# Bucket loop of a GNN kernel: the transposed selection laid out by pairs of tiles

## The chip, the cores and the metric

The kernel runs on one core of one Trainium2 chip (trn2). The metric is the device time of one execution in microseconds (us), lower is better. Times of the kernel before are a median of 3 runs.

## The reference, cut to what matters

```python
h = h @ W_in + b_in                                    # 6250 nodes, 64 -> 128 features
def layer(hc, p):                                      # 4 layers
    m = jnp.concatenate([hc[row], hc[col]], axis=1)    # 206250 edges
    m = jax.nn.silu(m @ w1 + b1)
    m = jax.nn.silu(m @ w2 + b2)                       # 64 values for each edge
    agg = jax.ops.segment_sum(m, row, num_segments=N)
    z = jnp.concatenate([hc, agg], axis=1)
    z = jax.nn.silu(z @ m1 + c1)
    z = z @ m2 + c2
    return (hc + z, None)
return layernorm(x + h @ W_out + b_out)
```

The edges are the pairs (src, dst). `row` is the node that receives the sum and whose row is gathered for the first half of the input; `col` is the other end.

## The kernel before, in words

**The sort.** A first stage, once in an execution, sorts the edges by the node that receives. The 6250 nodes are cut into NB = 50 buckets of 125. Each bucket gets BTS = 36 tiles of 128 slots, one edge for each slot. For each slot the tables `src_rows_d` and `dst_rows_d` in DRAM hold the number of the edge's row in a table of 128 rows, and `recv[slot, bucket, tile]`, bf16 in SBUF with the slot on the partition, holds the local number of the receiving node. At the end of this stage VectorE makes `lane1_t`, a constant: 1, 2, ... 128, each value repeated TPQ = 8 times in a row (L761 and L762).

**The bucket loop.** Each of the 4 layers then runs over 25 pairs of buckets, written as a hardware loop. A bucket is five units of work (`UNITS`): one of 4 tiles and four of 8 tiles. Five engines run the same sequence of units, each with a lag of its own:

- SyncE loads the row numbers of unit n, broadcast over all partitions (`ids_bc`).
- VectorE compares them with the partition's number into `pick` (L824, unit n), a selection matrix whose columns are the slots.
- TensorE gathers and sums the rows of both ends by matmuls with `rows` and `tab_b` as the stationary operands and `pick` as the moving one (`before_silu`, unit n).
- ScalarE applies SiLU (L1006), TensorE multiplies by the second weights, as `s1` times `w2_sb` in float32 (`second`, unit n-1), after one matmul of `ones_b` with `b2_parts` that lays the bias into PSUM. ScalarE applies SiLU again (L1016) and makes the first bf16 part of the result (L1020).
- VectorE makes the second and third bf16 parts (L849, L852, L854; unit n-3), so that the three parts, 192 columns for each tile, carry the float32 value.
- VectorE makes the transposed selection `pick_t` of unit n-3 (L832): for each slot (partition), node lane p and tile t it is 1 where `recv` equals p + 1.
- TensorE sums the messages into the nodes (`sums`, unit n-3): for each of the unit's tiles a matmul with the 128 columns of `pick_t` for this tile as the stationary operand and the 192 columns of `msg3` as the moving one, all accumulated in `agg_ps`. VectorE reduces the three parts at a bucket's end (L842).

All matmuls are issued by one helper (L1051), so rows of the trace tell them apart by the tiles that they name: `psum<-msg,pick_t` are those of `sums`, `psum<-pick,rows` and `psum<-pick,tab_b` those of `before_silu`, `psum<-b_parts,ones_b` and `psum<-w_sb,s` those of `second`. A matmul is two instructions: LDWEIGHTS brings the stationary operand into the array, MATMUL streams the moving one.

The order of TensorE's work within a unit is `before_silu(n)`, `sums(n-3)`, `second(n-1)`. At the head of `sums` TensorE waits for two semaphores, one for `pick_t` and one for the third part of the messages; the second of them is carried by the first LDWEIGHTS itself:

```python
pe.wait_ge(pick_t_ready[s], cnt + 1)
pe.wait_ge(msg3_ready[s], cnt + 1)
...
    last = mm(agg_ps[:, b, 0:3 * EH], pick_t[:, s, :, t], ...
```

VectorE's order within a unit is L824 (unit n), L832 (n-3), L842 at a bucket's end, then L849, L852, L854 (n-3). L849 waits for ScalarE's L1020.

`pick_t` is laid out as `[P, 2, P, TPQ]` in bf16: two buffers, 128 node lanes, 8 tiles innermost. The stationary operand of tile t is `pick_t[:, s, :, t]`, so its 128 columns lie 8 elements or 16 bytes apart.

Of the kernel before, what the change touches and what calls it, by code (L numbers as in the profile page):

```python
# [5 lines left out]
BF16 = mybir.dt.bfloat16  # L6
I32 = mybir.dt.int32
ALU = mybir.AluOpType
# [6 lines left out]
P = 128  # L15
TPQ = 8
PPQ = TPQ // 2
# [4 lines left out]
def done(n):  # L22


    return n + 1
# [7 lines left out]
def build_gnn(nc, x, src, dst, W_in, b_in, eW1, eb1, eW2, eb2, nW1, nb1, nW2, nb2, W_out, b_out, out):  # L33
    N, F = x.shape
    E = src.shape[0]
    H = W_in.shape[1]
    L, _, EH = eW1.shape
    assert H == P and EH * 2 == P and F == EH

# [37 lines left out]
    UNITS = [(0, 4)] + [(u, TPQ) for u in range(4, BTS, TPQ)]  # L77
    NU = len(UNITS)
    assert sum(n for _, n in UNITS) == BTS and CS + 2 < 200
    QW = 6  # L80
    NW = NQ // QW
# [28 lines left out]
    with ExitStack() as ctx:  # L110
        def sb(name, shape, dt, c=ctx):
            return c.enter_context(nc.sbuf_tensor(name, shape, dt))

        def sem(name, n=0):
            if n:
                return [ctx.enter_context(nc.semaphore(f"{name}{k}")) for k in range(n)]
            return ctx.enter_context(nc.semaphore(name))
# [5 lines left out]
        part = sb("part", [P, 1], F32)  # L123
        part1 = sb("part1", [P, 1], F32)
        lane = sb("lane", [P, P], F32)
        lane1_t = sb("lane1_t", [P, P, TPQ], BF16)
        pick3 = sb("pick3", [P, 3], F32)


# [22 lines left out]
        recv = sb("recv", [P, NB, BTS], BF16)  # L152
# [86 lines left out]
        tab_f = tab_work[:, 0:2 * GT * P].rearrange("p (s t c) -> p s t c", s=2, c=P)  # L239
        tab_r1 = tab_work[:, 2 * GT * P:3 * GT * P].rearrange("p (s t c) -> p s t c", s=2, c=EH)  # L240
        win_r1 = tab_work[:, 3 * GT * P:3 * GT * P + 2 * QW * EH].rearrange("p (s q c) -> p s q c", s=2, c=EH)
        pick_t = sb("pick_t", [P, 2, P, TPQ], BF16)
        rows = sb("rows", [P, 2, 3, EH], BF16)
        spill_at = sb("spill_at", [P, 2], I32)
        spill_g = sb("spill_g", [P, 2, EH], F32)
# [20 lines left out]
        agg_ps = psum[:, 4:6, :]  # L266
# [41 lines left out]
        ids_in, pick_ready, pick_t_ready = sem("ids_in", 2), sem("pick_ready", 2), sem("pick_t_ready", 2)  # L308
# [23 lines left out]
        def unit(i, n):  # L332

            return (i, n) if n >= 0 else (i - 1, n + 2 * NU)
# [25 lines left out]
        def bc(ap, shape, *dims):  # L360
            for d in dims:
                ap = ap.unsqueeze(d)
            return ap.to_broadcast(shape)
# [176 lines left out]
        def _(v):  # L540
            V = nc.vector
# [4 lines left out]
            def step(ins):  # L546

                n_seq[0] += 1
                ins.then_inc(seq, 1)
                v.wait_ge(seq, n_seq[0])  # L550
# [133 lines left out]
            for q in range(NQ):  # L684
                b = (q + LEAD) // BG - 1
# [39 lines left out]
            k = P  # L725
# [32 lines left out]
                v.wait_ge(scattered, DMA * (j + 1))  # L758
                v.sem_inc(turn, 1)
            v.wait_ge(rows_out, 2 * DMA)  # L760
            step(V.tensor_copy(lane1_t[:, :, :], bc(lane[:, :], [P, P, TPQ], 2)))  # L761
            step(V.tensor_scalar(lane1_t[:, :, :], lane1_t[:, :, :], 1.0, None, ALU.add))  # L762
            step(V.memset(tab_a[:, NB:NB + 2, :, :], 0.0))
            v.sem_inc(sorted_, 1)
# [2 lines left out]
            for l, pair, odd in layers(v):  # L767
# [17 lines left out]
                for g in range(NG + 1):  # L785
                    if g < NG:
                        s, n = g % 2, l * NG + g
# [6 lines left out]
                    if g:  # L794
                        s, n, at = (g - 1) % 2, l * NG + g - 1, slice((g - 1) * GT, g * GT)
# [5 lines left out]
                for w in range(NW):  # L801
                    s, at = w % 2, slice(w * QW, (w + 1) * QW)
# [6 lines left out]
                def cells(i, n, first=False, last=False):  # L809
                    if not last:  # L810

                        b, (u, tiles) = n // NU, UNITS[n % NU]
                        s, cnt = n % 2, l * SU + i * NU + n // 2
                        v.wait_ge(ids_in[s], 2 * DMA * (cnt + 1))
                        if not (first and n < NU):

                            i5, n5 = unit(i, n - NU)
                            v.wait_ge(pre_ready[n5 % 2], done(l * SU + i5 * NU + n5 // 2 + 1))
                        elif n == 2:

                            v.wait_ge(tab_done, (l + 1) * NTAB)
                            for k in range(2):
                                v.wait_ge(table_out[k], DMA * NG * (l + 1))
                        V.tensor_scalar(pick[:, n % NU, :, 0:tiles * P], ids_bc[:, s, :, 0:tiles * P], part1[:, 0:1], None,  # L824
                                        ALU.is_equal).then_inc(pick_ready[s], 1)
                    if not (first and n < 3) and not (last and n > 2):

                        i3, n3 = unit(i, n - 3)
                        b, (u, tiles) = n3 // NU, UNITS[n3 % NU]
                        s, cnt = n3 % 2, l * SU + i3 * NU + n3 // 2  # L830
                        v.wait_ge(agg_ready[s], done(cnt))
                        V.tensor_tensor(pick_t[:, s, :, 0:tiles], lane1_t[:, :, 0:tiles],  # L832
                                        bc(recv[:, bass.ds(2 * i3 + b, 1), u:u + tiles].rearrange("p o t -> p (o t)"),
                                           [P, P, tiles], 1), ALU.is_equal).then_inc(pick_t_ready[s], 1)
                    if not (first and n < 5) and not (last and n > 4):
                        i5, n5 = unit(i, n - 5)
                        if n5 % NU == NU - 1:

                            b = n5 // NU
                            cnt = l * SU + i5 * NU + n5 // 2  # L840
                            v.wait_ge(agg_ready[n5 % 2], done(cnt + 1))
                            V.reduce_sum(agg[:, bass.ds(2 * i5 + b, 1), :].rearrange("p o e -> p (o e)"),  # L842
                                         agg_ps[:, b, 0:3 * EH].rearrange("p (k e) -> p e k", e=EH),
                                         AX.X).then_inc(bucket_out[b], 1)
                    if not (first and n < 3) and not (last and n > 2):
                        i3, n3 = unit(i, n - 3)
                        tiles, s, cnt = UNITS[n3 % NU][1], n3 % 2, l * SU + i3 * NU + n3 // 2
                        v.wait_ge(hi_ready[s], cnt + 1)
                        V.tensor_tensor(msg_r1[:, s, 0:tiles, :], msg[:, s, 0:tiles, :], msg3[:, s, 0:tiles, 0, :],  # L849
                                        ALU.subtract).then_inc(r1_ready[s], 1)  # L850
                        v.wait_ge(r1_ready[s], cnt + 1)
                        V.tensor_copy(msg3[:, s, 0:tiles, 1, :], msg_r1[:, s, 0:tiles, :]).then_inc(mid_ready[s], 1)  # L852
                        v.wait_ge(mid_ready[s], cnt + 1)
                        V.tensor_tensor(msg3[:, s, 0:tiles, 2, :], msg_r1[:, s, 0:tiles, :], msg3[:, s, 0:tiles, 1, :],  # L854
                                        ALU.subtract).then_inc(msg3_ready[s], 1)

                over_units(v, cells, 5)


# [189 lines left out]
        def _(pe):  # L1049
            def mm(o, a, b, start=True, stop=True):  # L1050
                return nc.tensor.matmul(o, a, b, start=start, stop=stop)  # L1051
# [27 lines left out]
            for g in range(NG):  # L1079
                s = g % 2  # L1080
                if g >= 2:
                    pe.wait_ge(h_ready, (g - 1) * GT)
                for i in range(GT):
                    last = mm(xt_ps[s][0:F, i * P:i * P + NT], x_sb[0:NT, g * GT + i, :], ident[0:NT, 0:NT])
                last.then_inc(x_tr, 1)
                pe.wait_ge(x_tr_out, g + 1)
                for i in range(GT):
                    last = mm(grp_ps[s][:, i * P:i * P + NT], W_in_sb[:, :], xT[:, s, i * NT:(i + 1) * NT])
# [51 lines left out]
            for q in range(NQ):  # L1140
                if q == 0:
                    rank(0)
                b = (q + LEAD) // BG - 1
# [9 lines left out]
            for t in range(BTS):  # L1153
                last = mm(psum[:, t // 10, t % 10 * NB:(t % 10 + 1) * NB], slots[0:NB, t * P:(t + 1) * P], ident_b[0:NB, 0:NB])
# [10 lines left out]
            for l, pair, odd in layers(pe):  # L1165
                pe.wait_ge(weights, DMA * N_WEIGHTS * (l + 1))
                for g in range(NG):
# [3 lines left out]
                    for i in range(GT):  # L1171
                        n = g * GT + i
                        last = mm(grp_ps[g % 2][0:NT, i * P:(i + 1) * P], hT[:, n * NT:(n + 1) * NT], w1_sb[:, :])
# [44 lines left out]
                def sums(i, n):  # L1218

                    b, (u, tiles) = n // NU, UNITS[n % NU]  # L1220
                    s, cnt = n % 2, l * SU + i * NU + n // 2
                    pe.wait_ge(pick_t_ready[s], cnt + 1)
                    pe.wait_ge(msg3_ready[s], cnt + 1)
                    if u == 0:
                        pe.wait_ge(bucket_out[b], done(l * NI + i))
                    for m in range(tiles):

                        t = m // 2 + (m % 2) * (tiles // 2)
                        last = mm(agg_ps[:, b, 0:3 * EH], pick_t[:, s, :, t],
                                  msg3[:, s, m, :, :].rearrange("p k e -> p (k e)"),  # L1230
                                  start=u + m == 0, stop=u + m == BTS - 1)
                    last.then_inc(agg_ready[s], 1)
# [33 lines left out]
                for g in range(NG):  # L1266
                    if g >= 2:
                        pe.wait_ge(aggT_ready, l * NG + g - 1)
                    for i in range(GT):
                        last = mm(grp_ps[g % 2][0:EH, i * P:i * P + NT], agg[0:NT, g * GT + i, :], ident[0:NT, 0:NT])  # L1270
# [3 lines left out]
                for k in range(NCH + 1):  # L1274
# [6 lines left out]
                    if k:  # L1281
                        n0, w = CHUNKS[k - 1]
# [5 lines left out]
            for g in range(NG):  # L1288
                if g >= 2:
                    pe.wait_ge(o_out, g - 1)  # L1290
                for i in range(GT):
                    n = g * GT + i
                    last = mm(grp_ps[g % 2][0:NT, i * F:(i + 1) * F], hT[:, n * NT:(n + 1) * NT], W_out_sb[:, :])
# [25 lines left out]
```

## Time and profile before

| what | value |
|---|---|
| median of 3 runs | 4715.37 us (4711.45 to 4717.51) |
| the profiled execution's own time | 4709.57 us |
| its span, first to last instruction | 4707.8 us |
| mean granted TensorE clock over the span | 0.869 of full speed |
| TensorE matmul busy | 4122.5 us (88%) |
| TensorE weight load busy | 3261.7 us (69%) |
| VectorE busy | 3602.5 us (77%) |
| ScalarE busy | 1883.5 us (40%) |

Busy time of an engine is the union of its instructions' records. Matmuls are pipelined, so their records overlap and each record is longer than the time by which the next one is held back; the distance between the starts of two matmuls is the better measure of what one costs. "PEld" are the LDWEIGHTS, "PE" the MATMULs.

### The profile page before, as it was taken

What the parts mean: (1) busy time and instruction counts of PE and PEld (TensorE: products, weight loads), DVE (VectorE), ACT (ScalarE), POOL (GpSimd) and SP (SyncE); (2) the same over time, 40 slices, a digit from 0 to 9 for tenths busy, and PEclk for the clock granted to TensorE, in tenths of its full rate; (3) what the DMA queues carried; (4) which work ended last, traced back from release to release, by engine and by line L of the source; (5) the groups of instructions that cost most, each with busy time, mean ns of one, the idle gap of its engine ahead of it and who ended that gap; (6) DMA issues with size and microseconds to landing.
All of it is one profiled execution on the core that took longest, in us unless ns stands there. A gap on an engine that the chain in (4) does not pass through costs nothing.

```text
span 4707.8 us, 153280 instructions
## 1 busy us (share of the span) xinstructions
PE 4122.5 (88%) x61934; PEld 3261.7 (69%) x61934; DVE 3602.5 (77%) x6196; ACT 1883.5 (40%) x3570; POOL 387.1 (8%) x518
## 2 busy tenths in 40 slices
PE   4799993299999994999999949999999499999994
PEld 4344441288888872888888728888887288888872
DVE  3666667299999972899999728999998289999983
ACT  1000000155555532555555325555554255555540
POOL 1000000100000001000000011000000110000000
PEclk8555555599999996999999969999999699999996
DMA  2000000245455532445555324455553154555531
GB/s 57 1 0 0 1 0 8 69 153 153 152 153 152 152 89 61 148 152 153 152 152 153 94 50 150 152 152 152 152 153 104 44 149 153 152 153 152 153 100 28
DMA packets 408933, 512.61 MB, mean 109 GB/s; under 512 B 141933, under 2 KB 199310, under 8 KB 408718
## 3 DMA queue, kind: packets, MB, share of 16 engines
q1 hardware_dynamic: 396917, 501.52, 36.4%
q0 software_dynamic: 7040, 7.10, 1.1%
q10 hardware_dynamic: 4860, 2.48, 0.2%
q8 instruction: 70, 1.15, 0.1%
q14 instruction: 46, 0.37, 0.0%
HBM read 493.12 MB, written 17.82 MB: 109 GB/s over the span
## 4 chain that ended last, share of the span: by engine, by line
PE 82%; issue 11%; DVE 3%; POOL 1%; DMA 1%; ACTq 1%; ACT 0%; POOLq 0%; DVEq 0%; SPq 0%
PE psum L1051 82%; ACTq L932 1%; POOL tab_a L514 1%; POOL tab_b L519 1%; DMA aggT<-in_x_dram 0%; DVE oh L634 0%; DMA gath<-dst_table,g_idx 0%; DMA spill_g<-dst_table,spill_at 0%; DVE a_i L661 0%; DMA records<-rec,pos_i 0%; DVE osd L666 0%; DVE recv L711 0%; POOL gath L498 0%; ACT xT L951 0%; DVE spill_d L704 0%
## 5 line engine op out<-in xcount | busy, mean ns | idle before, releaser
L1016 ACT ACTIVATE msg<-psum 128x512 f32<-128x512 f32 (+1 forms) x1000 | 554.4, 554 | 1078.6 <-PE psum L1051 1078.6
L1051 PE MATMUL psum<-pick,rows 125*64 125x512 bf16 (+1 forms) x6000 | 779.6, 368 | 217.8 <-ACT rows L997 217.8
L1051 PE MATMUL psum<-w_sb,s 128*128 128x128 f32 x7208 | 969.1, 275 | 1.2 <-ACT s L1033 1.2
L1051 PEld LDWEIGHTS psum<-w_sb,s 128*128 128x128 f32 x7208 | 948.5, 192 | 22.3 <-ACT s L1033 1.6
L1051 PEld LDWEIGHTS psum<-pick,tab_b 128*64 128x64 bf16 x36000 | 840.6, 113 | 164.8 <-issue 1.2
L1051 PE MATMUL psum<-pick,tab_b 128*64 128x80 bf16 (+5 forms) x36000 | 859.0, 199 | 0.0
L1051 PE MATMUL psum<-msg,pick_t 128*128 128x192 bf16 x7200 | 815.9, 254 | 12.0 <-DVE msg L854 12.0
L849 DVE TENSOR_TENSOR msg_r<-msg 128x512 f32<-128x512 f32 (+1 forms) x1000 | 635.9, 636 | 208.8 <-ACT msg L1020 201.9
L824 DVE TENSOR_SCALAR pick<-ids_bc,part 128x2048 bf16<-128x2048 bf16 (+1 forms) x1000 | 700.0, 700 | 45.3 <-DMA ids_bc<-dst_rows_d 41.0
L1006 ACT ACTIVATE s<-psum 128x512 f32<-128x512 f32 (+1 forms) x1000 | 557.8, 558 | 322.8 <-PE psum L1051 322.3
L1051 PEld LDWEIGHTS psum<-msg,pick_t 128*128 128x128 bf16 x7200 | 636.9, 147 | 51.2 <-issue 13.3
L854 DVE TENSOR_TENSOR msg<-msg_r,msg 128x512 bf16<-128x512 f32 (+1 forms) x1000 | 639.0, 639 | 34.4
L832 DVE TENSOR_TENSOR pick_t<-lane_t,recv 128x1024 bf16<-128x1024 bf16 (+1 forms) x1000 | 632.1, 632 | 0.0
L1020 ACT CAST msg<-msg 128x512 bf16<-128x512 f32 (+1 forms) x1000 | 576.3, 576 | 31.7
L1051 PEld LDWEIGHTS psum<-pick,rows 125*64 125x64 bf16 x6000 | 255.8, 109 | 421.7 <-ACT rows L997 219.0
L852 DVE CAST msg<-msg_r 128x512 bf16<-128x512 f32 (+1 forms) x1000 | 400.4, 400 | 34.2
L1051 PE MATMUL psum<-picks,osd 128*128 128x144 bf16 x1620 | 414.2, 428 | 2.1 <-issue 2.1
L1051 PEld LDWEIGHTS psum<-picks,osd 128*128 128x128 bf16 x1620 | 232.1, 143 | 193.5 <-issue 30.4
L1051 PE MATMUL psum<-b_parts,ones_b 128*128 128x512 bf16 (+2 forms) x1004 | 359.1, 358 | 0.0
L507 POOL DMA_INDIRECT spill_g<-dst_table,spill_at x200 | 233.3, 1167 | 164.0 <-POOL spill_at L504 160.6
L504 POOL COPY spill_at<-spill_idx 128x1 int32 (+1 forms) x200 | 36.6, 183 | 2541.7 <-PE psum L1051 2541.7
L965 ACT CAST slots<-psum 128x80 bf16<-128x80 f32 x54 | 12.2, 225 | 573.4 <-PE psum L1051 573.4
(227 smaller groups left out, 2479.5 us busy)
## 6 DMA issues: line engine op xcount, KB each, us to landing
ids_bc<-src_rows_d SPq DMA_DIRECT2D x800, 256.0 KB, 3.1
ids_bc<-dst_rows_d SPq DMA_DIRECT2D x800, 256.0 KB, 3.6
ids_bc<-src_rows_d SPq DMA_DIRECT2D x200, 128.0 KB, 2.7
ids_bc<-dst_rows_d SPq DMA_DIRECT2D x200, 128.0 KB, 3.0
msg<-dst_table SPq DMA_DIRECT2D x216, 32.0 KB, 1.7
src_table<-pick SPq DMA_DIRECT2D x40, 156.2 KB
dst_table<-pick SPq DMA_DIRECT2D x40, 156.2 KB
spill_g<-dst_table,spill_at POOLq DMA_INDIRECT x200, 3.3
```

The source lines that it names most:

```text
L507: G.indirect_dma_start(out=spill_g[:, b, :], out_offset=None, in_=dst_table, in_offset=bass.IndirectOffsetOnAxis(ap=spill_at[:, b:b + 1], ...
L514: G.tensor_tensor(tab_a[0:NT, at, 2, :], tab_r1[0:NT, g % 2, :, :], tab_a[0:NT, at, 1, :], ALU.subtract).then_inc(tab_done, 1)
L519: G.tensor_tensor(tab_b[:, at, 2, :], win_r1[:, w % 2, :, :], tab_b[:, at, 1, :], ALU.subtract).then_inc(tab_done, 1)
L824: V.tensor_scalar(pick[:, n % NU, :, 0:tiles * P], ids_bc[:, s, :, 0:tiles * P], part1[:, 0:1], None, ALU.is_equal).then_inc(pick_ready[s], 1)
L832: V.tensor_tensor(pick_t[:, s, :, 0:tiles], lane1_t[:, :, 0:tiles], bc(recv[:, bass.ds(2 * i3 + b, 1), u:u + tiles].rearrange("p o t -> p ...
L849: V.tensor_tensor(msg_r1[:, s, 0:tiles, :], msg[:, s, 0:tiles, :], msg3[:, s, 0:tiles, 0, :], ALU.subtract).then_inc(r1_ready[s], 1)
L852: V.tensor_copy(msg3[:, s, 0:tiles, 1, :], msg_r1[:, s, 0:tiles, :]).then_inc(mid_ready[s], 1)
L854: V.tensor_tensor(msg3[:, s, 0:tiles, 2, :], msg_r1[:, s, 0:tiles, :], msg3[:, s, 0:tiles, 1, :], ALU.subtract).then_inc(msg3_ready[s], 1)
L1006: A.activation(s1[:, s, 0:tiles // 2 * P], pre_ps[:, s, 0:tiles // 2 * P], ACT.Silu).then_inc(s1_ready[s], 1)
L1016: A.activation(msg[:, s, 0:tiles, :].rearrange("p t e -> p (t e)"), z_ps[:, s, 0:tiles * EH], ACT.Silu).then_inc(msg_set, 1)
L1020: A.copy(msg3[:, s, 0:tiles, 0, :], msg[:, s, 0:tiles, :]).then_inc(hi_ready[s], 1)
L1051: return nc.tensor.matmul(o, a, b, start=start, stop=stop)
```

## The change

`pick_t` becomes `[P, 2, PPQ, P, 2]` with PPQ = 4: two buffers, 4 pairs of tiles, 128 node lanes, 2 tiles of a pair innermost. The stationary operand of tile t is `pick_t[:, s, t // 2, :, t % 2]`, whose 128 columns lie 2 elements or 4 bytes apart. The comparison L832 writes the same number of elements, now in the order pair, lane, tile of the pair; `lane1_t` shrinks to two copies of each value and is read again for each pair, and `recv` is read in pieces of two elements, each repeated over the 128 lanes. No instruction is added, removed or moved on any engine, and no wait changes.

```diff
-        lane1_t = sb("lane1_t", [P, P, TPQ], BF16)
+        lane1_t = sb("lane1_t", [P, P, 2], BF16)
...
-        pick_t = sb("pick_t", [P, 2, P, TPQ], BF16)
+        pick_t = sb("pick_t", [P, 2, PPQ, P, 2], BF16)
...
-            step(V.tensor_copy(lane1_t[:, :, :], bc(lane[:, :], [P, P, TPQ], 2)))
+            step(V.tensor_copy(lane1_t[:, :, :], bc(lane[:, :], [P, P, 2], 2)))
...
-                        V.tensor_tensor(pick_t[:, s, :, 0:tiles], lane1_t[:, :, 0:tiles],
-                                        bc(recv[:, bass.ds(2 * i3 + b, 1), u:u + tiles].rearrange("p o t -> p (o t)"),
-                                           [P, P, tiles], 1), ALU.is_equal).then_inc(pick_t_ready[s], 1)
+                        V.tensor_tensor(pick_t[:, s, 0:tiles // 2, :, :], bc(lane1_t[:, :, :], [P, tiles // 2, P, 2], 1),
+                                        bc(recv[:, bass.ds(2 * i3 + b, 1), u:u + tiles].rearrange("p o (k w) -> p (o k) w", w=2),
+                                           [P, tiles // 2, P, 2], 2), ALU.is_equal).then_inc(pick_t_ready[s], 1)
...
-                        last = mm(agg_ps[:, b, 0:3 * EH], pick_t[:, s, :, t],
+                        last = mm(agg_ps[:, b, 0:3 * EH], pick_t[:, s, t // 2, :, t % 2],
```

## Rows read from the trace of the kernel before

**Rows 1.** Page, part 1: busy us (share of span) xinstructions.

```profile
PE 4122.5 (88%) x61934; PEld 3261.7 (69%) x61934; DVE 3602.5 (77%) x6196; ACT 1883.5 (40%) x3570; POOL 387.1 (8%) x518
```

**Rows 2.** Windows of the bucket loop and of the sort.

```profile
core 0: us, PE busy (x) PEld busy (x) DVE busy (x) ACT busy (x) POOL busy (x), PEclk, DMA share, GB/s
2000.00:2200.00 200.00, 200.00 (x3713) 172.95 (x3710) 182.72 (x332) 109.70 (x205) 17.62 (x26) 1.00 0.51 152
...
250.00:700.00 450.00, 429.91 (x1571) 208.77 (x1570) 300.06 (x397) 19.79 (x86) 0.00 (x0) 0.50 0.00 1
```

**Rows 3.** Timeline of VectorE in the bucket loop: start, length, instruction.

```profile
1997.21 0.35 DVE L842 TENSOR_REDUCE agg<-psum 128x192 f32 x1
...
2005.85 0.69 DVE L854 TENSOR_TENSOR msg<-msg_r,msg 128x512 bf16<-128x512 f32 x1
...
2012.90 0.35 DVE L842 TENSOR_REDUCE agg<-psum 128x192 f32 x1
...
2028.61 0.35 DVE L842 TENSOR_REDUCE agg<-psum 128x192 f32 x1
```

**Rows 4.** Waits in the same 200 us: who for whom, total us, times, longest.

```profile
ACT msg L1016 <- PE psum L1051: 69.6, 64, 1.3
ACT s L1006 <- PE psum L1051: 19.3, 51, 0.7
...
DVE msg_r L849 <- ACT msg L1020: 10.4, 29, 0.5
DVE pick L824 <- DMA ids_bc<-dst_rows_d: 1.1, 2, 0.8
```

**Rows 5.** Groups by form, whole span: the matmuls of `sums` (busy, mean, idle before).

```profile
L1051 PE MATMUL psum<-msg,pick_t 128*128 128x192 bf16 x7200 | 815.9, 254 | 12.0 <-DVE msg L854 12.0
```

**Rows 6.** Tile pick_t, one `sums` group of 8: ns min/median/max.

```profile
L1051 PEld LDWEIGHTS psum<-msg,pick_t x8: 143/144/165, 2007.6 to 2008.2; 128*128 128x128 bf16 x8
L1051 PE MATMUL psum<-msg,pick_t x8: 246/246/304, 2007.6 to 2008.2; 128*128 128x192 bf16 x8
```

**Rows 7.** Timeline of PE, that group: its first 2, first 3 and all 8.

```profile
2007.60 0.39 PE L1051 MATMUL psum<-msg,pick_t 128*128 128x192 bf16 x2
...
2007.60 0.47 PE L1051 MATMUL psum<-msg,pick_t 128*128 128x192 bf16 x3
...
2007.60 0.88 PE L1051 MATMUL psum<-msg,pick_t 128*128 128x192 bf16 x8
```

**Rows 8.** Groups by form, weight loads with 128 columns in bf16, 2000 to 2200 us.

```profile
L1051 PEld LDWEIGHTS psum<-msg,pick_t 128*128 128x128 bf16 x464 | 41.0, 147 | 2.5
...
L1051 PEld LDWEIGHTS psum<-b_parts,ones_b 128*128 128x128 bf16 x64 | 6.3, 98 | 0.0
```

**Rows 9.** Tile rows, head of one `before_silu`; then ones_b: ns min/median/max.

```profile
L1051 PEld LDWEIGHTS psum<-pick,rows x6: 106/109/110, 2009.0 to 2009.2; 125*64 125x64 bf16 x6
L1051 PE MATMUL psum<-pick,rows x4: 379/391/403, 2009.0 to 2009.2; 125*64 125x512 bf16 x4
...
L1051 PE MATMUL psum<-b_parts,ones_b x64: 272/379/380, 2002.1 to 2199.6; 128*128 128x512 bf16 x51, 128*128 128x256 bf16 x13
```

**Rows 10.** Timeline of PE: float32 matmuls of `second`, and a group in the sort.

```profile
2005.10 1.05 PE L1051 MATMUL psum<-w_sb,s 128*128 128x128 f32 x8
...
401.17 7.69 PE L1051 MATMUL psum<-picks,osd 128*128 128x144 bf16 x30
```

**Rows 11.** Groups by form, whole span: VectorE's comparison L832 and L849.

```profile
L849 DVE TENSOR_TENSOR msg_r<-msg 128x512 f32<-128x512 f32 x800 | 552.1, 690 | 185.5 <-ACT msg L1020 178.6
L832 DVE TENSOR_TENSOR pick_t<-lane_t,recv 128x1024 bf16<-128x1024 bf16 x800 | 548.0, 685 | 0.0
...
L832 DVE TENSOR_TENSOR pick_t<-lane_t,recv 128x512 bf16<-128x512 bf16 x200 | 84.1, 420 | 0.0
L849 DVE TENSOR_TENSOR msg_r<-msg 128x256 f32<-128x256 f32 x200 | 83.8, 419 | 23.3 <-ACT msg L1020 23.3
```

**Rows 12.** Timeline of VectorE at the end of the sort.

```profile
832.30 0.69 DVE L761 CAST lane_t<-lane 128x1024 bf16<-128x1024 f32 x1 [4.03 <-DMA records<-rec,pos_i]
833.02 0.43 DVE L762 TENSOR_SCALAR lane_t<-lane_t 128x1024 bf16<-128x1024 bf16 x1
```

## The prediction

> **What bounds the kernel now.** I read the page's busy times first: TensorE's matmuls cover 88% of the span, VectorE 77% [rows 1]. Those are averages over sort and loop, so I went on to the windows. In 200 us of the bucket loop TensorE is busy for all 200 at the full granted clock of 1.00, VectorE for 182.7 [rows 2]. The waits of the same stretch name nobody for whom TensorE waited, while ScalarE and VectorE wait for it: ScalarE directly, VectorE through ScalarE, 10.4 us in L849 [rows 4]. Over the whole span the matmuls of `sums` had only 12.0 us of idle time before them [rows 5]. The loop is bound by TensorE's stream of work.
>
> The period of a bucket comes from L842, which runs once in each: 1997.21, 2012.90, 2028.61, so 15.7 us for one bucket [rows 3]. There are 4 layers x 50 buckets = 200 of them, 3140 us of the 4708. A bucket has one unit of 4 tiles and four of 8, 36 tiles; 200 x 36 is the 7200 matmuls of [rows 5], and 200 x 5 = 1000 groups of `sums`, as L832 confirms with x800 and x200 [rows 11].
>
> **Where a weight load of pick_t costs time.** In one group of eight, the MATMUL records last 246 ns, but the longest is 304 [rows 6]. The timeline shows which: the first two together take 0.39 us, so the second starts 0.39 - 0.246 = 0.144 us after the first; the third comes 0.47 - 0.39 = 0.08 us later; and from the second to the eighth it is (0.88 - 0.39) / 6 = 0.082 us each [rows 7]. So inside a group the matmuls follow at 82 ns, the stream of 192 columns, and the loads of their stationary operands are hidden. At the head nothing hides the load, since the LDWEIGHTS itself carries the wait: the first matmul is held 304 - 246 = 58 ns for it.
>
> That those 58 ns are the load and not a wake-up is shown by the head of `before_silu`, which waits in the same manner and loads 64 neighbouring columns: 403 ns against the 379 ns of a matmul of 512 columns whose load is hidden, 24 ns exposed [rows 9]. Its LDWEIGHTS record is 106 ns, so 82 ns of that record are fixed; in `sums` 143 - 58 = 85 are. The record of a load is then 82 to 85 ns plus the time the array waits. `ones_b` has 128 columns in bf16 as `pick_t` has, but next to each other, and its record is 98 ns [rows 8], so a dense load would hold the array for 98 - 85 = 13 ns. The pitch of 16 bytes costs 45 ns, and it is paid once in a group.
>
> **The change part by part.**
>
> 1. *The load at the head of each `sums` group.* If a pitch of 4 bytes loads like neighbouring columns, the head gets 58 - 13 = 45 ns shorter, 5 x 45 = 225 ns in a bucket, 1000 x 45 ns = **-45.0 us**. All of it lies on TensorE, which sets the period. No row shows a bf16 load at 4 bytes, so the bounds: below, 0, if the pitch makes no difference; above, the whole 58 ns, 58 us. Two rows at other pitches stand between. The matmuls of the sort read their 144 columns 60 bytes apart: (7.69 - 0.428) / 29 = 0.250 us each, 1.74 ns a column [rows 10], where the clock of 0.50 [rows 2] that is 1.2 GHz would need 0.83. The float32 matmuls of `second` read 128 columns 4 bytes apart in (1.05 - 0.275) / 7 = 0.111 us, 0.87 ns a column [rows 10], against 82 / 192 = 0.43 ns for neighbouring bf16. So a wide pitch is slow, and 4 bytes cost at most half of it; halving the 58 ns would give 29 us. I take 45, because the float32 price is just twice the bf16 one, which the wider data explain without the pitch, and because `ones_b` is nearest in kind: a load, bf16, 128 columns.
>    The Trainium skill, Advanced Engine Details and Errata, SBUF Cachelines, says that SBUF has lines of 16 bytes and that two hits on a line are enough for full speed. No row here tests the line itself; by it a pitch of 16 bytes is one hit a line and 4 bytes are four, and the sum would be the 45 us.
>
> 2. *Loads inside a group.* They start with the matmul before them and must be ready 82 ns later; 58 fit. Shortening what is hidden gives 0.
>    The same skill speaks against the change altogether: TensorE: Matmul & The Clock Gate, Part 2, lets TensorE pull LDWEIGHTS ahead of matmuls in flight. For seven of eight loads the trace agrees; were it so at the head too, the sum would be 0, but the 304 ns of [rows 6] show that it isn't.
>
> 3. *The comparison L832.* Same elements, same types; two of its operands are walked differently. Before it takes 685 ns for 1024 elements and 420 for 512 [rows 11], so (685 - 420) / 512 = 0.52 ns an element and 154 fixed. The 512-element form already reads `recv` in rows of four where the other has rows of eight, and shows no price for a row's turn. Rows of two: 0 ns, and if it does cost, VectorE has a cushion: the wait in L849, 10.4 us over 200 / 15.7 = 12.7 buckets, 0.82 us a bucket [rows 4], and the third parts are made well ahead of `sums` (L854 ends at 2006.54 and the matmuls start at 2007.60 [rows 3, 7]). Of the cushion the faster TensorE takes 0.225.
>
> 4. *The constant.* L761 and L762 write 256 in place of 1024 elements, at the end of the sort where every engine waits for VectorE: 0.69 + 0.43 us [rows 12]. A quarter of what lies above 0.154 us each leaves 0.29 + 0.22: **-0.6 us**.
>
> Sum: -45.6 us. The profiled execution took 4709.6, so 4664.0; the median of 4715.4 lies 5.8 above that execution, and against it the forecast is **4670 us**, 1.0% faster.
>
> **What is late next.** After the cut a bucket should last 15.48 us. VectorE still waits 0.82 - 0.225 = 0.6 us in it, so TensorE stays the bound.
>
> **The rivals.**
>
> *A. The load gains only in part.* A load that fetches neighbouring pairs in one access gets one useful element of each at 4 bytes, and runs at half the dense rate: 2 x 13 = 26 ns, a gain of 32 ns at each head, 32 us and 0.6, so 4683. For it: the factor of two between 0.87 and 0.43 ns. Against it: that factor is float32's anyway. The Trainium skill describes such a fetch of 32 bits in TensorE: Matmul & The Clock Gate, Weight-path perf modes. Chance 0.12; the 29 us of the bound falls here too.
>
> *B. The change doesn't do what it says.* The load costs 58 ns at every pitch that isn't dense, or the 58 ns turn out to be a wait that any first load in 128 columns has. Then only the constant is left: 4715. For it: nothing in the trace has a bf16 load at 4 bytes. Against it: [rows 8] with [rows 9]. Chance 0.09.
>
> *C. L832 gets slower and VectorE becomes the bound.* Place: the same unit, between L824 and L849. If the short rows of `recv` throw the comparison back to one element at a time, the price is that of L849 in float32, (690 - 419) / 256 = 1.06 ns an element [rows 11]: 154 + 1085 = 1239 ns for 1024 elements (+554) and +277 for 512. A bucket gets 4 x 554 + 277 = 2.49 us of VectorE, less the 0.82 that it waits today: 1.67 us x 200 = 334 us, so 5049. It decides from +0.82 / 4.5 = 0.18 us for each 8-tile comparison (865 ns): beyond that the kernel is slower than before, and from (0.82 - 0.225) / 4.5 = 0.13 us (815 ns) on the gain is eaten. Against it: rows of eight and of four cost alike, and a pair is still two neighbours. Chance 0.07.
>
> *D. As forecast.* Chance 0.72.
>
> **How the numbers follow.** The time is D's. D and A together hold 0.84, so the range reaches from the upper bound of the load, 58 + 0.6 us or 4657, to A's 4683 with the bound of 29 us at 4686 and the spread of the three runs (6 us over it), 4691. B and C are left out, 0.16. A difference within 0.2%, 9.4 us, is about what a measurement of this kernel can't tell from no change. Faster by more than that: D and A, 0.84. Within: B, 0.09. Slower: C, 0.07.
>
> **What the profile afterwards would show.** LDWEIGHTS `psum<-msg,pick_t` at 98 ns in place of 143 (A: 111, B: 143); the longest MATMUL of a `sums` group at 259 in place of 304 (A: 272); the first two of a group 0.34 us in place of 0.39; L832 at 685 and 420 as before; L842 every 15.48 us; and L849's wait for L1020 down by a quarter, TensorE still without a wait. I am wrong if L832 rises above 815 ns, if the head still shows 304, or if the head falls and the period does not, for then TensorE waits elsewhere.

## The result and the profile after

The changed kernel takes 4665.62 us (median of 4 runs, 4663.94 to 4667.12) against 4716.44 us for the kernel before on the same chip (4711.45 to 4718.81): ratio 0.9894, 95% interval 0.9876 to 0.9911. It is faster by 51 us, with an interval of 42 to 58; the span of the profiled execution fell from 4707.8 to 4662.1 us, by 45.7.

The tile `pick_t` in 10 us of the bucket loop of the changed kernel, duration in ns as min/median/max:

```profile
L1051 PEld LDWEIGHTS psum<-msg,pick_t x20: 97/98/100, 1202.0 to 1208.3; 128*128 128x128 bf16 x20
L1051 PE MATMUL psum<-msg,pick_t x20: 246/246/258, 1202.0 to 1208.4; 128*128 128x192 bf16 x20
```

Against [rows 6] the weight load's record went from 143 to 98 ns, the record of the dense `ones_b` in [rows 8], and the longest matmul from 304 to 258; the median stays at 246. So the head of a group now waits 12 ns for its load (258 - 246) in place of 58.

The groups by form, over the whole span, and the waits in 200 us of the loop:

```profile
L1051 PEld LDWEIGHTS psum<-msg,pick_t 128*128 128x128 bf16 x7200 | 544.7, 98 | 51.8 <-issue 13.5
...
L1051 PE MATMUL psum<-msg,pick_t 128*128 128x192 bf16 x7200 | 769.4, 248 | 12.1 <-DVE msg L854 12.1
...
L832 DVE TENSOR_TENSOR pick_t<-lane_t,recv 128x1024 bf16<-128x1024 bf16 x800 | 547.3, 684 | 0.0
...
L832 DVE TENSOR_TENSOR pick_t<-lane_t,recv 128x512 bf16<-128x512 bf16 x200 | 83.6, 418 | 0.0
```

```profile
ACT msg L1016 <- PE psum L1051: 68.0, 65, 1.3
ACT s L1006 <- PE psum L1051: 19.7, 52, 0.7
...
DVE msg_r L849 <- ACT msg L1020: 7.8, 27, 0.4
```

The matmuls of `sums` are busy 769.4 us where it was 815.9 [rows 5], 46.5 us less over all 1000 heads. L832 costs what it did [rows 11], VectorE's wait in L849 shrank from 10.4 to 7.8 us [rows 4], and still nobody is named for whom TensorE waited. The effect on the loop, from L842, once in each of the 50 buckets of the first layer; the first line is the kernel before, whose value [rows 3] gave for two buckets only:

```profile
L842 DVE TENSOR_REDUCE agg<-psum x50: 346/350/358, 957.3 to 1723.6; 128x192 f32 x48, 128x64 f32<-128x192 f32 x2
```

and the changed kernel:

```profile
L842 DVE TENSOR_REDUCE agg<-psum x50: 347/351/356, 953.7 to 1708.4; 128x192 f32 x48, 128x64 f32<-128x192 f32 x2
```

766.3 us became 754.7 for 49 buckets: 11.6 / 49 = 237 ns a bucket, 47 ns for each of its 5 groups. The end of the sort:

```profile
831.82 0.29 DVE L761 CAST lane_t<-lane 128x256 bf16<-128x256 f32 x1 [3.99 <-DMA records<-rec,pos_i]
832.14 0.23 DVE L762 TENSOR_SCALAR lane_t<-lane_t 128x256 bf16<-128x256 bf16 x1
```

as expected against [rows 12]. One thing isn't an effect: the page counts 61334 matmul records against 61934 loads, and the missing ones are `ones_b` matmuls in many groups, so that TensorE shows as busy for only 198 of 200 us there is a gap in the records.

### The profile page after: what moved, and what is told of

Same layout as the page of the kernel before. It is cut to its first block, busy times and chain, and to the rows that moved or that the text cites. A ratio compares the mean times of both kernels' runs of the same rounds, so it can differ in the third digit from the quotient of the medians.

```text
span 4662.1 us, 152680 instructions
## 1 busy us (share of the span) xinstructions
PE 4042.9 (87%) x61334; PEld 3213.2 (69%) x61934; DVE 3598.8 (77%) x6196; ACT 1880.0 (40%) x3570; POOL 388.4 (8%) x518
## 4 chain that ended last, share of the span: by engine, by line
PE 81%; issue 11%; DVE 3%; POOL 2%; DMA 1%; ACTq 1%; ACT 0%; POOLq 0%; DVEq 0%; SPq 0%
PE psum L1051 81%; ACTq L932 1%; POOL tab_a L514 1%; POOL tab_b L519 1%; DMA aggT<-in_x_dram 0%; DMA spill_g<-dst_table,spill_at 0%; DVE oh L634 0%; DMA gath<-dst_table,g_idx 0%; DVE a_i L661 0%; DMA records<-rec,pos_i 0%; DVE osd L666 0%; DVE recv L711 0%; POOL gath L498 0%; ACT xT L951 0%; DVE spill_d L704 0%
## 5 line engine op out<-in xcount | busy, mean ns | idle before, releaser
L1051 PE MATMUL psum<-msg,pick_t 128*128 128x192 bf16 x7200 | 769.4, 248 | 12.1 <-DVE msg L854 12.1
L849 DVE TENSOR_TENSOR msg_r<-msg 128x512 f32<-128x512 f32 (+1 forms) x1000 | 635.2, 635 | 167.4 <-ACT msg L1020 162.2
L832 DVE TENSOR_TENSOR pick_t<-lane_t,recv 128x1024 bf16<-128x1024 bf16 (+1 forms) x1000 | 630.9, 631 | 0.0
L1051 PEld LDWEIGHTS psum<-msg,pick_t 128*128 128x128 bf16 x7200 | 544.7, 98 | 51.8 <-issue 13.5
L661 DVE TENSOR_REDUCE a_i<-psum 128x30 int32<-128x1530 f32 x54 | 94.5, 1751 | 151.8 <-PE psum L1051 151.7
```

Source lines behind the costliest of these rows:

```text
L661: V.tensor_reduce(a_i[:, :], v_ps.rearrange("p b (i t) -> p t b i", t=TG), AX.XY, ALU.min).then_inc(least, 1)
L832: V.tensor_tensor(pick_t[:, s, 0:tiles // 2, :, :], bc(lane1_t[:, :, :], [P, tiles // 2, P, 2], 1), bc(recv[:, bass.ds(2 * i3 + b, 1), u:u ...
```

## The experiments

Ratios are to the kernel before on the same chip. The prediction had left one thing argued only: why the first load of a group shows, and others don't. It named the wait that the LDWEIGHTS carries.

### The pitch: 8, 32 and 2 bytes

`pitch8` takes rows of four tiles:

```diff
-        pick_t = sb("pick_t", [P, 2, PPQ, P, 2], BF16)
+        pick_t = sb("pick_t", [P, 2, TPQ // 4, P, 4], BF16)
...
-                        last = mm(agg_ps[:, b, 0:3 * EH], pick_t[:, s, t // 2, :, t % 2],
+                        last = mm(agg_ps[:, b, 0:3 * EH], pick_t[:, s, t // 4, :, t % 4],
```

> Columns of a stationary operand 8 bytes apart, rows of four tiles. Measured so far: exposed load 58 ns at 16 bytes, 12 ns at 4 bytes. Theory 'two in 16 bytes are enough': a load as at 4 bytes, LDWEIGHTS record 98 ns, longest MATMUL of a sums group 258, time as the change, 4666 us. Rival 'each block of 16 bytes that is touched costs the same' (0.45 ns a block, 128 blocks at 16 bytes, 32 at 4 bytes, where 14 ns would look like the dense 12): 64 blocks are 29 ns, record 114, longest MATMUL 275, 16 us more than the change, 4682 us. L832 stays at 684 ns in both.

Measured: 4680.4 us, ratio 0.9933 (0.9911 to 0.9956). The tile in 10 us:

```profile
L1051 PEld LDWEIGHTS psum<-msg,pick_t x20: 111/113/133, 1201.8 to 1208.8; 128*128 128x128 bf16 x20
L1051 PE MATMUL psum<-msg,pick_t x20: 246/246/275, 1201.8 to 1208.9; 128*128 128x192 bf16 x20
```

113 and 275 against 98 and 258: about 28 ns at the head, half of 58 and 16 ns more than the change. By the ratios the kernel is 18 us above the change, by the medians, which come from different chips, 15; 1000 heads of 16 ns are 16. Two wanted columns in 16 bytes are not enough for full speed.

`pitch32` doubles the row of the kernel before:

```diff
-        pick_t = sb("pick_t", [P, 2, P, TPQ], BF16)
+        pick_t = sb("pick_t", [P, 2, P, 2 * TPQ], BF16)
```

> Columns 32 bytes apart, the kernel before with twice the row. Both theories of the 16-byte block: no worse than 16 bytes, record 143 ns, longest MATMUL 304, 4716 us as before. Rival 'the price grows with the distance': a load of 116 ns no longer fits under the 82 ns of a matmul, the seven loads inside a group show too (34 ns each), the spacing in a group rises to about 116 ns and the time by 1000 x 58 + 6200 x 34 ns, about 270 us. The comparison L832 writes rows of eight with gaps; 685 ns if the mode needs only neighbours in a row, 1230 ns if it needs one run.

Measured: 4709.4 us, ratio 0.9990 (0.9977 to 1.0003).

```profile
L1051 PEld LDWEIGHTS psum<-msg,pick_t x20: 142/144/166, 1200.7 to 1207.3; 128*128 128x128 bf16 x20
L1051 PE MATMUL psum<-msg,pick_t x20: 246/246/303, 1200.8 to 1207.4; 128*128 128x192 bf16 x20
```

The price stops growing at 16 bytes. Over the four pitches the exposed load is 12, 28, 58 and 57 ns for 32, 64, 128 and 128 touched blocks of 16 bytes. 64 and 128 blocks cost 0.45 ns each; 32 blocks would be 14 ns by that, and cost the 12 that a dense load takes too. That blocks of 16 bytes are what counts is read from these four pitches; no other block size fits both the halving at 8 bytes and the standstill at 32.

`dense` lays each tile's 128 columns next to each other, and the comparison reads `recv` as single repeated elements:

```diff
-        pick_t = sb("pick_t", [P, 2, PPQ, P, 2], BF16)
+        pick_t = sb("pick_t", [P, 2, TPQ, P], BF16)
...
+                        V.tensor_tensor(pick_t[:, s, 0:tiles, :], bc(lane1_t[:, :], [P, tiles, P], 1),
+                                        bc(recv[:, bass.ds(2 * i3 + b, 1), u:u + tiles].rearrange("p o t -> p (o t)"),
+                                           [P, tiles, P], 2), ALU.is_equal).then_inc(pick_t_ready[s], 1)
```

> Columns next to each other (2 bytes), one run of 128 for each tile; the comparison then reads each value of recv as a single element repeated. Load: record 98 ns, as at 4 bytes, in every theory. Comparison: if single elements take it out of the two-a-step rate, 1239 ns for 1024 elements and 697 for 512, VectorE needs 2.49 us more in a bucket and waits 0.8 today, so the bucket grows by 1.67 us and the time is about 5049 us (prediction's rival C, here forced). If it keeps its rate, 4666 us, and the pairs were not needed.

Measured: 4927.4 us, ratio 1.0463 (1.0439 to 1.0488). Groups by form over the whole span (busy, mean ns), then 200 us of the loop:

```profile
L832 DVE TENSOR_TENSOR pick_t<-lane_t,recv 128x1024 bf16<-128x1024 bf16 x800 | 975.0, 1219 | 0.0
...
L832 DVE TENSOR_TENSOR pick_t<-lane_t,recv 128x512 bf16<-128x512 bf16 x200 | 137.1, 686 | 0.0
```

```profile
2000.00:2200.00 200.00, 185.39 (x3439) 158.89 (x3438) 195.40 (x309) 101.54 (x190) 21.09 (x24) 1.00 0.47 142
```

The comparison costs what rival C said, 1219 and 686 ns, and VectorE binds: 195 of 200 us busy, TensorE 185. The load is at 98 ns and buys nothing. Where C was off is the total, 216 us above the kernel before in place of 334: VectorE had 1.36 us idle in a bucket by [rows 2] (17.3 of 200 us), and C had counted only the 0.82 of L849's wait. A layer's L842 now spans 1768.0 - 950.4 = 817.6 us:

```profile
L842 DVE TENSOR_REDUCE agg<-psum x50: 349/352/357, 950.4 to 1768.0; 128x192 f32 x48, 128x64 f32<-128x192 f32 x2
```

16.69 us a bucket against 15.64: +1.05 for 4 x 0.534 + 0.266 = 2.40 us of work, so 1.35 us of it cost nothing. The same layer as one window:

```profile
965.40:1754.20 788.80, 734.04 (x13679) 628.59 (x13675) 772.58 (x1223) 404.65 (x753) 76.77 (x90) 1.00 0.49 142
```

VectorE is idle for 16.2 us in 47.3 buckets, 0.34 in each. So 1.0 us of the 1.35 went into its idle time; the rest is seen as records that overlap more, since its busy time rose from 14.3 us a bucket [rows 2] to 16.3 and so by less than 2.40. The pair of copies is thus what makes the change possible: two neighbours keep the comparison's rate, one repeated element doesn't.

### Head or every load

`head_dense` is the kernel before with the first load in each group made dense, `head_wide` the changed kernel with the first made wide. The first matmul then takes a constant as its stationary operand, so both kernels leave out the selection of one tile in each unit:

```diff
-                        last = mm(agg_ps[:, b, 0:3 * EH], pick_t[:, s, :, t],
+                        last = mm(agg_ps[:, b, 0:3 * EH], ident_b[:, :] if m == 0 else pick_t[:, s, :, t],
```

```diff
-                        last = mm(agg_ps[:, b, 0:3 * EH], pick_t[:, s, t // 2, :, t % 2],
+                        last = mm(agg_ps[:, b, 0:3 * EH], wide[:, :, 0] if m == 0 else pick_t[:, s, t // 2, :, t % 2],
```

> The kernel before (16 bytes), but the first matmul of each sums group takes a dense constant (the identity in bf16) as stationary operand; it leaves out the selection of one tile in each unit. Theory 'only the load at the head of a group shows': the whole gain of the change, 47 us, so 4669 us, with the other loads at 143 ns. Rival 'every load costs something': 1000 of 7200 loads are made dense and give 1/7 of the gain, 7 us, 4709 us.

> The change (4 bytes), but the first matmul of each sums group takes a constant whose columns are 16 bytes apart; it leaves out the selection of one tile in each unit. Theory 'only the load at the head shows': all the gain is lost with 1 load in 7, 4712 us as before, a bucket 15.70 us, longest MATMUL 304, the other loads still 98 ns. Rival 'every load gives its share': 1/7 of the gain is lost, 4673 us.

Measured: `head_dense` 4658.5 us, 0.9890 (0.9868 to 0.9912); `head_wide` 4709.4 us, 0.9996 (0.9984 to 1.0008). The tiles of `head_wide` in 600 us, first the head, then the others:

```profile
L1053 PEld LDWEIGHTS psum<-msg,wide x191: 142/142/145, 1001.7 to 1598.1; 128*128 128x128 bf16 x191
L1053 PE MATMUL psum<-msg,wide x191: 302/303/306, 1001.7 to 1598.1; 128*128 128x192 bf16 x191
...
L1053 PEld LDWEIGHTS psum<-msg,pick_t x1185: 97/98/124, 1001.8 to 1598.6; 128*128 128x128 bf16 x198
L1053 PE MATMUL psum<-msg,pick_t x1185: 246/246/246, 1001.9 to 1598.7; 128*128 128x192 bf16 x198
```

and the same two lines of `pick_t` in `head_dense`:

```profile
L1051 PEld LDWEIGHTS psum<-msg,pick_t x1202: 140/143/148, 1002.4 to 1599.6; 128*128 128x128 bf16 x172
L1051 PE MATMUL psum<-msg,pick_t x1202: 245/246/246, 1002.5 to 1599.7; 128*128 128x192 bf16 x172
```

One load in a group, fast or slow, carries all of the gain. The others are hidden at 143 ns as at 98: in neither kernel does one of their matmuls last longer than 246 ns.

### Why the head shows: waits

`wait_before` and `wait_after` take the wait for `pick_t` out of the head of `sums` and put it two pieces of `before_silu` earlier; `wait_both` also moves the wait for `pick`:

```diff
+                        if ahead and m == len(at) - 2:
+                            ia, na = ahead
+                            pe.wait_ge(pick_t_ready[na % 2], l * SU + ia * NU + na // 2 + 1)
...
-                    pe.wait_ge(pick_t_ready[s], cnt + 1)
```

```diff
-                    pe.wait_ge(pick_ready[s], done(cnt + 1))
-                    pe.wait_ge(rows_ready[b], l * (NI + 1) + i + 1)
+                    if n < 2:
+                        pe.wait_ge(pick_ready[s], done(cnt + 1))
+                    if n % NU == 0:
+                        pe.wait_ge(rows_ready[b], l * (NI + 1) + i + 1)
...
+                        if nxt and k == tiles // 2 - 1:
+                            pe.wait_ge(pick_ready[nxt[1] % 2], done(l * SU + nxt[0] * NU + nxt[1] // 2 + 1))
```

> The kernel before (16 bytes), with the wait for pick_t moved from the head of sums to two pieces of before_silu earlier, so that the head's LDWEIGHTS has one wait and no semaphore instruction ahead of it. Today the last matmul of before_silu (80 columns, 33 ns) is followed by sums 134 ns later. Theory 'the load shows because the semaphore instruction keeps it from being issued under the matmuls before it': the gap falls to about 33 to 60 ns and the load is partly covered, so 70 to 130 ns less in each group of 1000, 4585 to 4645 us. Rival 'the load shows because it carries a wait of its own': at most the 51 ns of the semaphore instruction go and the longest MATMUL stays 304, 4660 us or more.

> The change (4 bytes) with the same moved wait. Theory 'semaphore instruction': the gap falls as in wait_before, and since the load is then covered the pitch is worth less than 47 us between the two kernels (0 to 25). Rival 'its own wait exposes it': the pitch is still worth 47 us, this kernel 4615 us or more.

> wait_after, and the wait for pick of the next unit moved into the last matmul of second where both lie in one iteration, the wait for rows kept only at a bucket's start. The gap between the last matmul of second and the head of before_silu is 205 ns where matmuls of second follow each other in 111. Theory 'semaphore instruction': up to 90 ns less in about 800 of 1000 units, 40 to 72 us below wait_after, if VectorE's 0.6 us of waiting in a bucket, less what wait_after took of it, leaves room; if VectorE binds first, no less than 200 x 14.6 us for the loop, about 4500 us in all. Rival: no difference to wait_after.

Measured: 4711.8 us, 0.9993 (0.9981 to 1.0006); 4664.4 us, 0.9894 (0.9868 to 0.9920); 4664.4 us, 0.9899 (0.9876 to 0.9922). Nothing moved: `wait_before` stands with the kernel before, the other two with the change at 0.9894. The timeline of `wait_both` shows both gaps where they were:

```profile
1203.38 1.05 PE L1051 MATMUL psum<-w_sb,s 128*128 128x128 f32 x8
1204.36 0.84 PE L1051 MATMUL psum<-pick,rows 125*64 125x512 bf16 x6
1205.03 0.91 PE L1051 MATMUL psum<-pick,tab_b 128*64 128x32 bf16 x39
1205.87 0.84 PE L1051 MATMUL psum<-msg,pick_t 128*128 128x192 bf16 x8
```

A matmul of `second` has a record of 0.275 us and one of `tab_b` of 0.20. So the last matmul of `second` starts at 1203.38 + 1.05 - 0.275 = 1204.155 and `before_silu` 0.205 us later; the last of `tab_b` starts at about 1205.94 - 0.20 = 1205.74 and `sums` 0.13 later. The theory of the semaphore instruction fell. These runs left its rival standing, that the wait on the load itself exposes it, since that wait had stayed. What both gaps have in common is another thing: on one side stand stationary operands of 64 columns (`128*64`, `125*64`: rows times columns), on the other of 128.

### Why the head shows: 64 against 128 columns

`swap_before` and `swap_after` put `second` ahead of `sums` in each unit, in the kernel before and in the changed one. The waits stay where they are:

```diff
-                    if not (first and n < 3):
-                        sums(*unit(i, n - 3))
                     if not (first and n < 1) and not (last and n > 0):
                         second(*unit(i, n - 1))
+                    if not (first and n < 3):
+                        sums(*unit(i, n - 3))
```

> The kernel before (16 bytes) with second ahead of sums in each unit, so that the first load with 128 columns after the 64-column ones of before_silu is the dense ones_b and sums follows matmuls of 128 columns. Theory 'a load for all 128 columns can't be pulled under matmuls that use 64-column halves of the array, so the first one after them shows, waits or not': the group of sums starts 111 ns after the last matmul of second, no MATMUL of it lasts 304, the exposed load is ones_b's 12 ns, and the kernel gains what the change gained, 47 us, without it: 4665 us. Rival 'the head shows because its LDWEIGHTS carries the wait for the messages': the longest MATMUL of sums stays 304, no gain, 4712 us.

> The change (4 bytes) with the same swap. Theory '64-column halves': the pitch no longer matters, so the same time as swap_before within 0.1%, 4665 us, a bucket 15.46 us in both. Rival 'its own wait': 47 us below swap_before. That VectorE gets z earlier and frees agg later shifts its waits in both alike.

Measured: 4667.1 us, 0.9906 (0.9886 to 0.9925), and 4666.8 us, 0.9904 (0.9885 to 0.9924). The tile `pick_t` of `swap_before`, 600 us, then its `ones_b`:

```profile
L1051 PEld LDWEIGHTS psum<-msg,pick_t x1396: 140/143/149, 1000.5 to 1597.8; 128*128 128x128 bf16 x200
L1051 PE MATMUL psum<-msg,pick_t x1396: 245/246/246, 1000.6 to 1597.9; 128*128 128x192 bf16 x200
...
L1051 PE MATMUL psum<-b_parts,ones_b x194: 283/390/390, 1002.9 to 1599.6; 128*128 128x512 bf16 x155, 128*128 128x256 bf16 x39
```

All loads still take 143 ns at 16 bytes and still carry their waits, and not one matmul is held: the longest is 246. What is held now is `ones_b`, 390 ns against the 379 of [rows 9], by its own dense load. Its timeline:

```profile
1206.12 0.91 PE L1051 MATMUL psum<-pick,tab_b 128*64 128x32 bf16 x39
1206.95 0.39 PE L1051 MATMUL psum<-b_parts,ones_b 128*128 128x512 bf16 x1
1207.18 1.05 PE L1051 MATMUL psum<-w_sb,s 128*128 128x128 f32 x8
1208.07 0.82 PE L1051 MATMUL psum<-msg,pick_t 128*128 128x192 bf16 x8
1208.82 0.52 PE L1051 MATMUL psum<-pick,rows 125*64 125x256 bf16 x6
```

`sums` starts 1208.07 - (1207.18 + 1.05 - 0.275) = 0.11 us after the last matmul of `second`, with no gap beyond its stream. The gap ahead of `before_silu` now stands behind `sums`: 1208.82 - (1208.07 + 0.82 - 0.246) = 0.176 us after a matmul of 0.082, 94 ns beyond the stream, as it was 205 - 111 = 94 behind `second`. So the load shows because it follows 64-column work, and the order alone gives all that the change gives; together they give it once.

### Fewer turns

`pairs` and `pairs_before` turn TensorE's order round in odd units, and ScalarE's two activations with it, so that the array goes from 64 to 128 columns once in two units:

```diff
-                    if not last:
+                    if not last and n % 2 == 0:
                         before_silu(i, n)
...
                         second(*unit(i, n - 1))
+                    if not last and n % 2:
+                        before_silu(i, n)
```

> The change (4 bytes) with TensorE's work of odd units turned round (sums, second, before_silu) and ScalarE's with it, so that two before_silu and two sums/second follow each other and the array goes from 64-column halves to 128 columns and back once in two units. Each way costs about 100 ns beyond the stream (134 ns from a matmul of 33 ns, 205 from one of 111). Theory '64-column halves': 500 round trips fewer of 101 + 12 + 94 ns, 103 us below the change, 4562 us, a bucket 14.95 us, if VectorE follows (in the dense run it was busy for 98% of a bucket; today it needs about 14.35 + 0.35 us of one); if VectorE or the new order stalls TensorE, between that and 4665 us, and the waits then name msg3 (L854) or L1016. Rival 'the 100 ns belong to the semaphores': four waits at heads are as many as before, so no gain, 4665 us.

> The same order with the old layout (16 bytes). Theory '64-column halves': half of the sums groups now follow a matmul of 128 columns and hide their load, so the pitch is worth half of what it was, 500 x 47 ns, 24 us above the run pairs; half of the groups have a longest MATMUL of 304. Rival 'its own wait exposes it': 47 us above pairs, every group 304.

Measured: 4744.7 us, 1.0067 (1.0043 to 1.0091), and 4767.8 us, 1.0115 (1.0089 to 1.0141). The forecast of 4562 failed. The waits of `pairs` in 200 us of the loop say where to look, with the groups of its `sums` over the whole span:

```profile
DVE msg_r L849 <- ACT msg L1022: 13.9, 24, 1.3
...
PEld psum L1055 <- issue: 10.0, 16, 1.2
PE psum L1055 <- DVE msg L854: 6.2, 6, 1.0
```

```profile
L1055 PEld LDWEIGHTS psum<-msg,pick_t 128*128 128x128 bf16 x7200 | 565.3, 98 | 175.9 <-issue 150.8
...
L1055 PE MATMUL psum<-msg,pick_t 128*128 128x192 bf16 x7200 | 762.5, 247 | 122.4 <-DVE msg L854 119.0
```

TensorE now waits for the third part of the messages: its idle time before the matmuls of `sums` is 122.4 us in place of 12.1, before their loads 175.9 in place of 51.8. The timeline shows that the turns themselves went as the theory has it:

```profile
1209.74 0.90 PE L1055 MATMUL psum<-pick,tab_b 128*64 128x80 bf16 x42
1210.48 0.82 PE L1055 MATMUL psum<-pick,rows 125*64 125x512 bf16 x6
...
1212.60 1.05 PE L1055 MATMUL psum<-w_sb,s 128*128 128x128 f32 x8
1213.49 0.74 PE L1055 MATMUL psum<-msg,pick_t 128*128 128x192 bf16 x7
```

Between two `before_silu`, 64 columns on both sides, the next one starts 1210.48 - (1209.74 + 0.90 - 0.20) = 0.04 us after the last matmul; between `second` and `sums`, 128 on both, it is 1213.49 - (1212.60 + 1.05 - 0.275) = 0.115. Both heads still have their waits in the code, and neither has the gap of about 100 ns. It also answers a rival that the swap left open, that a head shows because short matmuls stand before it: those of `tab_b` are the shortest here, and the `before_silu` behind them isn't held.

The time can be placed too. The starts of TensorE's matmuls in the trace of `pairs` give 200.6 us for the 498 steps from `second` to a `sums` right behind it, where 112 ns each, the median, would be 56: 145 us of waiting. The steps from one `before_silu` to the next hold another 40. These 185 us of new waits, less the 103 that fewer turns should free, are 82, and the profiled span is 4743.9 - 4662.1 = 82 us above that of the change. So the turns were saved, and the new order lost more than they gave. The difference between the two runs is 23.2 us against the 500 x 47 = 24 of the theory, half of what the pitch is worth with a turn in each unit; the runs of each kernel spread over 16 and 23 us, so this agrees with the theory and doesn't prove it. Whether an order exists that saves the turns without these waits was not tried.

## Why the prediction was right, point by point

- *The bound.* TensorE's stream sets the loop. Right: 47 ns taken from each group came back as 237 ns a bucket, and four layers of 11.6 us make 46 us. The 15.7 us for a bucket came from two buckets; over 49 it is 15.64, and 15.40 after the change in place of 15.48.
- *The term.* 45 ns at each of 1000 heads, -45.0 us. Measured 46 at the head, whose matmul fell from 304 to 258, and 47 by the period; the load's record fell from 143 to 98. The profiled span fell by 45.7 us, with the constant's 0.6 as forecast. The medians differ by 51 with an interval that holds both.
- *The bounds.* I chose the dense load over the float32 row, which would have given 29 us. Right at 4 bytes; `pitch8` shows that the middle exists, at another pitch. One reason given, that the float32 price is float32's own, was not tested.
- *The hidden loads.* 0 for seven of eight, shown from both sides by `head_dense` and `head_wide`.
- *The reason for the head.* Wrong. The prediction says that nothing hides the load "since the LDWEIGHTS itself carries the wait". `swap_before` keeps the wait and hides the load. The load shows because it is the first with 128 columns after loads with 64. The sum survived because in this order both readings point to the same 1000 loads. A change that had moved waits on my reading would have given nothing, as three runs did.
- *The rules of the Trainium skill.* The Trainium skill, Advanced Engine Details and Errata, SBUF Cachelines, asks for at least two hits on a line of 16 bytes; the prediction took it that two are enough. The trace disagrees with that reading: 8 bytes, two hits, held the array 28 ns where 4 bytes held it 12. The measurement decides; the rule gave the right sum only since the change goes to four hits. The Trainium skill, TensorE: Matmul & The Clock Gate, Part 2, has loads pulled ahead of matmuls in flight. The traces agree within 128-column work, under `second` as well as within `sums` (no matmul over 246 ns in `swap_before`), and not across the change of width (304).
- *The comparison.* 684 and 418 ns, rows of two are free. C's price for one element at a time was right within 2% (1219 for 1239), its cushion was too small: 1.35 us a bucket and not 0.82. VectorE's idle share in the windows, 1.36, comes closer, though in part by luck: 0.34 us of it stayed idle even when VectorE was the bound. By an estimate from this one run, 1.35 / 4.5, L832 would have made the kernel slower than before from about 0.30 us more for each comparison of 8 tiles, and not from 0.18.

## What to carry to other kernels

A weight load can be free: here loads that would hold the array for 58 ns cost nothing behind matmuls of 82 and 111 ns with the same number of stationary columns. To find those that aren't covered, compare the longest MATMUL record of a group with its median, and multiply the difference by how often it occurs. When a stationary operand must be strided, put as many of its columns as possible into each 16 bytes, but check what the engine that writes it pays: here two neighbours kept VectorE's rate and one element would have cost 4.6%. And before costing a stall by its cause, ask what else changes at the same place: here the order of two groups of matmuls gave the same 47 us with no change of layout, and moving the waits gave nothing.

## What I had not expected of the hardware

- The price of a strided load goes with touched blocks of 16 bytes: 12, 28, 58 and 57 ns exposed at pitches of 4, 8, 16 and 32 bytes for 128 bf16 columns. A load of 64 neighbouring columns exposes more than one of 128: 24 ns (403 - 379 in [rows 9]) against 11 (390 - 379 in `swap_before`).
- Going between stationary operands of 64 and of 128 columns costs about 100 ns each way beyond the stream: 134 ns from a matmul that lasts 33, 205 from one that lasts 111 and 176 from one that lasts 82, whatever waits stand there. Where the width stays, in `pairs`, it costs nothing. With 1000 units that is an estimated 200 us of this kernel, four times what the change gave, and still there. What in the engine makes the gap was not shown.
